# Expert results added to the residual by DMA, in place of a gather stage

### What does this kernel compute?

```python
def _L1_ffn_ref(x, Wg, bg, W1, b1, W2, b2):
    B, S, D, E, H, K = (4, 512, 256, 8, 512, 2)
    gate_scores = x @ Wg + bg
    _, idx = jax.lax.top_k(gate_scores, K)
    mask = jax.nn.one_hot(idx, E, dtype=x.dtype).sum(axis=-2)
    ...
    h = jax.nn.gelu(jnp.einsum('td,edh->teh', xf, W1) + b1[None], approximate=False)
    y = jnp.einsum('teh,ehd->ted', h, W2) + b2[None]
    out = jnp.einsum('ted,te->td', y, mf)
    return out.reshape(Bv, Sv, Dv)
...
x = x + _L1_ffn_ref(_layernorm(x, axis=-1)[None], L1_ffn_Wg, ...)[0]
```

### What does the change do?

The residual is stored into `sums_out`, and each result tile is added to it by an indirect DMA of GpSimd (`compute_op=ALU.add`). Each row of `exp_rows` now carries its node's number behind its 256 values (264 elements a row), and that column is the index of the add. Two adds are in flight: each waits for the one two before it. A tile of padding rows follows each expert's rows, so that adds of different experts to the same node never overlap; padding rows are added to spare rows past the nodes. There are 212 tiles. Rows and results have a ring of four buffers, and a tile's buffer is loaded anew when its add has landed. The gather stage is gone; at the end two plain DMAs copy `sums_out` to the output, each one half.

```diff
-CAP = NP + P
-TILES = 2 * NT + X
-RING = 7
+CAP = NP + 2 * P
+TILES = 2 * NT + 2 * X
+RING = 4
...
-    x3_rows = dram("x3_rows", [NP, D])
-    exp_rows = dram("exp_rows", [X * CAP + X * P, D])
-    y_rows = dram("y_rows", [TILES * P, D])
+    sums_out = dram("sums_out", [NP + 2 * P, D])
+    exp_rows = dram("exp_rows", [X * CAP + X * P, EXT])
...
-                        act.activation(moved[:, b, :].rearrange("p (k c) -> p k c", k=HALVES), sums[:, :, ds(t * P, P)], ACT.Copy).then_inc(moved_done, 1)
+                        act.activation(moved[:, b, 0:D].rearrange("p (k c) -> p k c", k=HALVES), sums[:, :, ds(t * P, P)], ACT.Copy).then_inc(moved_done, 1)
+                        act.activation(moved[:, b, D:D + 1].bitcast(I32), token_i[:, ds(t, 1)], ACT.Copy).then_inc(moved_done, 1)
...
-                        v.tensor_scalar(mask_all[:, ds(t, 1), :].rearrange("p o x -> p (o x)"), rank[:, b, :], 2.0, None, ALU.is_lt)
...
-                        v.tensor_copy(place_all[:, ds(t, 1), :].rearrange("p o x -> p (o x)"), place[:, b, :]).then_inc(place_step, 1)
...
-                    for e in range(X):
-                        pool.indirect_dma_start(out=exp_rows[:, :], in_=zeros[:, :], in_offset=None,
-                                                out_offset=bass.IndirectOffsetOnAxis(ap=fill[:, e:e + 1], axis=0)).then_inc(zeros_out, 16)
+                    for k in range(2):
+                        for e in range(X):
+                            pool.indirect_dma_start(out=exp_rows[:, :], in_=blank[:, k, e, :], in_offset=None,
+                                                    out_offset=bass.IndirectOffsetOnAxis(ap=fill[:, k, e:e + 1], axis=0)).then_inc(zeros_out, 16)
...
-            rows = at(st, "s11_rows", [P, 2, D])
+            rows = at(st, "s11_rows", [P, RING, EXT])
...
-            y = at(st, "s11_y", [P, 2, D])
+            y = at(st, "s11_y", [P, RING, D])
...
+            def copy_out(eng, k):
+
+                for b in range(2):
+                    eng.wait_ge(y_out[b], 16 * (TILES // 2))
+                half = slice(k * (NP // 2), (k + 1) * (NP // 2))
+                eng.dma_start(out[half, :].rearrange("(q r) d -> q (r d)", r=16),
+                              sums_out[half, :].rearrange("(q r) d -> q (r d)", r=16)).then_inc(copied, 16)
+                eng.wait_ge(copied, 32)
...
+                    with sp.Fori(0, TILES // RING - 1) as i:
+                        for s in range(RING):
+                            sp.wait_ge(turned, i * RING + s + 3)
+                            sp.sem_inc(load_go, 1)
+                            sp.wait_ge(y_out[s % 2], 32 * i + 16 * (s // 2) + 16)
+                            sp.sem_inc(load_go, 1)
+                            load(i * RING + s + RING, s % 2, s)
+                    copy_out(sp, 0)
+
+                @block.gpsimd
+                def _(pool):
+                    def add_to_out(t, i, s):
+
+                        pool.wait_ge(y_done, t + 1)
+                        wait_past(pool, y_out[s % 2], i * 32 + s // 2 * 16)
+                        pool.sem_inc(out_go, 1)
+                        pool.indirect_dma_start(out=sums_out[:, :], in_=y[:, s, :], in_offset=None,
+                                                out_offset=bass.IndirectOffsetOnAxis(ap=rows[:, s, D:D + 1].bitcast(I32), axis=0),
+                                                compute_op=ALU.add).then_inc(y_out[s % 2], 16)
...
-                        wait_past(v, y_out[b], 16 * i)
-                        v.tensor_tensor(y[:, b, :], psY[b], b2_now[:, b, :], ALU.add).then_inc(y_done, 1)
+                        wait_past(v, y_out[s % 2], r * 32 + s // 2 * 16 - 32)
+                        v.tensor_tensor(y[:, s, :], psY[b], b2_now[:, b, :], ALU.add).then_inc(y_done, 1)
```

More of the change, by code:

```diff
@@ L1479, in gnn_kernel @@
         b2 = at(ctx, "exp_b2", [P, X, D])
-        slots = at(ctx, "slots", [P, NT, 2], I32)
         tile_row = at(ctx, "tile_row", [1, TILES], I32)
@@ L1485, in gnn_kernel @@
         count = at(scores_of, "count", [P, X])
-        mask_all = at(scores_of, "mask_all", [P, NT, X])
-        place_all = at(scores_of, "place_all", [P, NT, X])
         exp_in = sem("exp_in")
@@ L1514, in gnn_kernel @@
             place = at(st, "s9_place", [P, 2, X])
+            slots = at(st, "s9_slots", [P, NT, 2], I32)
             both = at(st, "s9_both", [P, 2, 1])
@@ L1517, in gnn_kernel @@
             staged = at(st, "s9_staged", [P, 2, 2], I32)
-            moved = at(st, "s9_moved", [P, 2, D])
+            moved = at(st, "s9_moved", [P, 2, EXT])
+            token_i = at(st, "s9_token_i", [P, NT], I32)
             psX = [bank(st, f"s9_psX{b}", D) for b in range(2)]
@@ L1542, in step @@
                         sp.wait_ge(x3_done, t + 1)
-                        sp.dma_start(x3_rows[ds(t * P, P), :], x3[:, b, :]).then_inc(x3_out[b], 16)
+                        sp.dma_start(sums_out[ds(t * P, P), :], x3[:, b, :]).then_inc(x3_out[b], 16)
                     load(0, 0)
@@ L1578, in scatter @@
                     def scatter(t, b):
-                        pool.wait_ge(moved_done, 2 * t + 2)
+                        pool.wait_ge(moved_done, 3 * t + 3)
                         pool.sem_inc(scatter_go, 1)
@@ L1588, in _ @@
                                        base=0, pattern=[[1, P]], channel_multiplier=-1).then_inc(const_i, 1)
+                    pool.iota(token_i[:, :], pattern=[[P, NT]], base=0, channel_multiplier=1).then_inc(const_i, 1)
                     pool.wait_ge(const, 3)
@@ L1635, in move @@
                         act.activation(staged[:, b, :], slots[:, ds(t, 1), :].rearrange("p o j -> p (o j)"), ACT.Copy).then_inc(moved_done, 1)
-                        act.activation(moved[:, b, :].rearrange("p (k c) -> p k c", k=HALVES), sums[:, :, ds(t * P, P)], ACT.Copy).then_inc(moved_done, 1)
+                        act.activation(moved[:, b, 0:D].rearrange("p (k c) -> p k c", k=HALVES), sums[:, :, ds(t * P, P)], ACT.Copy).then_inc(moved_done, 1)
+                        act.activation(moved[:, b, D:D + 1].bitcast(I32), token_i[:, ds(t, 1)], ACT.Copy).then_inc(moved_done, 1)
                     hold(0, 0)
                     hold(1, 1)
+                    act.wait_ge(const_i, 4)
+                    for b in range(2):
+                        act.activation(moved[:, b, D + 1:EXT], window[:, 0:EXT - D - 1], ACT.Copy)
                     exp_below(0, 0)
@@ L1746, in assign @@
                         if not isinstance(t, int) or t > 0:
-                            v.wait_ge(place_step, 5 * t)
+                            v.wait_ge(place_step, 4 * t)
                         v.tensor_tensor(place[:, b, :], psC[b][:, 0:X], count[:, :], ALU.add).then_inc(place_step, 1)
                     def count_on(t, b):
-                        v.wait_ge(place_step, 5 * t + 1)
+                        v.wait_ge(place_step, 4 * t + 1)
                         v.tensor_tensor(count[:, :], count[:, :], psC[b][:, X:2 * X], ALU.add).then_inc(place_step, 1)
-                        v.tensor_copy(place_all[:, ds(t, 1), :].rearrange("p o x -> p (o x)"), place[:, b, :]).then_inc(place_step, 1)
                     def of_chosen(t, b):
-                        v.wait_ge(place_step, 5 * t + 3)
+                        v.wait_ge(place_step, 4 * t + 2)
                         v.tensor_tensor(place[:, b, :], place[:, b, :], mask[:, b, :], ALU.mult).then_inc(place_step, 1)
                     def two_places(t, b):
-                        v.wait_ge(place_step, 5 * t + 4)
+                        v.wait_ge(place_step, 4 * t + 3)
                         v.tensor_reduce(both[:, b, :], place[:, b, :], AX.X, ALU.add)
@@ L1764, in note @@
                     def note(t, b):
-                        v.wait_ge(place_step, 5 * t + 5)
+                        v.wait_ge(place_step, 4 * t + 4)
                         v.sem_inc(noted_go, 1)
@@ L1811, in last_places @@
                         note(t, b)
-                    v.wait_ge(const_i, 3)
+                    v.wait_ge(const_i, 4)
                     v.tensor_scalar(lower[:, :, :], lower_i[:, :, :], 0.5, None, ALU.is_gt).then_inc(const, 1)
@@ L1836, in gnn_kernel @@
         with ExitStack() as st:
-            zeros = at(st, "s10_zeros", [P, D])
+            blank = at(st, "s10_blank", [P, 2, X, EXT])
+            rest = at(st, "s10_rest", [P, 2, EXT])
             line_i = at(st, "s10_line_i", [P, 1], I32)
+            rest_i = at(st, "s10_rest_i", [P, 2], I32)
             line = at(st, "s10_line", [P, 1])
+            fill = at(st, "s10_fill", [P, 2, X], I32)
+            row_i = at(st, "s10_row_i", [P, 2, X], I32)
+            row = at(st, "s10_row", [P, 2, X])
+            in_gap = at(st, "s10_in_gap", [P, X])
             tile_i = at(st, "s10_tile_i", [1, TILES], I32)
-            fill = at(st, "s10_fill", [P, X], I32)
             many_i = at(st, "s10_many_i", [P, X], I32)
@@ L1845, in gnn_kernel @@
             shift = at(st, "s10_shift", [P, X])
```

(158 more changed lines are left out.)

### What does the profiler show before the change?

How to read it: one execution, slowest core, us unless ns; L and a number is a source line. 1 busy time by engine, 2 the same in 40 slices (tenths; PEclk the granted TensorE clock), 3 DMA queues, 4 the chain that set the end, 5 groups by cost and what they waited for, 6 DMA issues and landing times. The chain is left out here.

```text
span 8830.3 us, 130762 instructions
## 1 busy us (share of the span) xinstructions
PE 5512.2 (62%) x27158; PEld 4591.0 (52%) x27158; DVE 4255.3 (48%) x12806; ACT 2168.1 (25%) x5921; POOL 3974.6 (45%) x4739
## 2 busy tenths in 40 slices
PE   9745555555555799943455555555555556689960
PEld 4334455554555699931344444444444444479960
DVE  5534444444444433355455555555555567733332
ACT  3200000000000133321222222222223234456640
POOL 1266666666666210013555555555555537700026
PEclk9866666666666899977666665666656565589985
DMA  7722222222222111146322222322222223322235
GB/s 298 270 86 86 85 86 86 85 87 86 85 86 85 55 53 52 51 132 181 83 80 80 80 80 76 83 81 78 76 81 82 80 92 111 109 72 70 70 102 177
DMA packets 432705, 856.27 MB, mean 97 GB/s; under 512 B 99091, under 2 KB 278627, under 8 KB 419078
## 3 DMA queue, kind: packets, MB, share of 16 engines
q0 software_dynamic: 179568, 497.45, 20.1%
q1 hardware_dynamic: 210614, 228.31, 8.2%
q10 hardware_dynamic: 42336, 128.87, 3.9%
HBM read 615.20 MB, written 239.07 MB: 97 GB/s over the span
## 5 line engine op out<-in xcount | busy, mean ns | idle before, releaser
L1190 PE MATMUL s_part<-s_pick,s_scaled 128*128 128x128 f32 x6656 | 1601.7, 405 | 1151.9 <-DVE s_scaled L1346 870.7
L1069 POOL DMA_INDIRECT s_rows<-xp_table,s_index x1664 | 1603.0, 963 | 1429.8 <-DVE s_scaled L1346 931.1
L352 PE MATMUL s_part<-s_pick,s_rows 128*128 128x128 f32 x6656 | 1468.8, 389 | 1145.3 <-DVE s_pick L360 769.2
L1190 PEld LDWEIGHTS s_part<-s_pick,s_scaled 128*128 128x128 f32 x6656 | 1334.8, 290 | 1387.6 <-DVE sums L1361 789.1
L323 POOL DMA_INDIRECT s_rows<-rel_table,s_staged x1664 | 1576.2, 947 | 987.0 <-issue 435.9
L352 PEld LDWEIGHTS s_part<-s_pick,s_rows 128*128 128x128 f32 x6656 | 1266.4, 278 | 1348.3 <-DVE s_pick L360 907.9
L1361 DVE SCALAR_TENSOR_TENSOR sums<-sums,s_old_share,s_part 128x256 f32 x1666 | 795.1, 477 | 1223.8 <-DMA xp_table<-s_xp 640.5
L373 DVE TENSOR_TENSOR sums<-sums,s_part 128x256 f32 x1666 | 702.0, 421 | 1291.1 <-issue 750.1
L1103 ACT ACTIVATE s_apart<-window,s_local 128x128 f32<-128x128 f32 x1664 | 531.6, 390 | 2050.4 <-PE s_part L1190 1199.6
L1346 DVE TENSOR_TENSOR s_scaled<-s_rows,s_share 128x256 f32<-128x256 f32 x1664 | 687.7, 413 | 66.5 <-issue 66.5
L360 DVE TENSOR_SCALAR s_pick<-window,s_local,s_weight 128x128 f32<-128x128 f32 x1669 | 592.7, 355 | 143.8 <-issue 90.7
(11 more groups left out here) (306 smaller groups left out, 6455.9 us busy)
## 6 DMA issues: line engine op xcount, KB each, us to landing
rel_table<-s_rows ACTq DMA_DIRECT2D x98, 1024.0 KB
s_rows<-rel_table,s_staged POOLq DMA_INDIRECT x1664
s_rows<-xp_table,s_index POOLq DMA_INDIRECT x1664
s_rows<-exp_rows SPq DMA_DIRECT2D x204, 128.0 KB, 2.0
y_rows<-s_y SPq DMA_DIRECT2D x204, 128.0 KB, 1.7
s_x<-in_x SPq DMA_DIRECT2D x196, 128.0 KB
s_mid<-mid_rows SPq DMA_DIRECT2D x98, 256.0 KB
x_rows<-s_x SPq DMA_DIRECT2D x196, 128.0 KB
```

The source lines that it names most:

```text
L352: mm = pe.matmul(part[s % PARTS][:, k, :], rows[:, s, k * P:(k + 1) * P], pick[:, s % PICKS, :], start=True, stop=True)
L1069: pool.indirect_dma_start(out=rows[:, b * BATCH + s, :], out_offset=None, in_=xp_table[:, :], in_offset=bass.IndirectOffsetOnAxis(ap=index ...
L1190: mm = pe.matmul(part[s % 4][:, k, :], scaled[:, s % SCALED, k * P:(k + 1) * P], pick[:, s % (2 * GRP), :], start=True, stop=True)
```

### How long did it take before?

| | |
|---|---|
| time, median of 3 runs | 8841.79 us (8813.45 to 8852.08) |
| the profiled execution's own time | 8832.09 us |
| its span | 8830.3 us, mean granted TensorE clock 0.707 |
| busy over the span | TensorE 62%, VectorE 48%, ScalarE 25%, GpSimd 45% |
| data moved, first slice of 40 | 298 GB/s |
| data moved, mean over the span | 97 GB/s |
| routing stage, 7340 to 7460 us | TensorE busy 78.61 of 120 us, VectorE 86.94, GpSimd 95.28, clock 0.50 |
| expert stage, 8000 to 8530 us | TensorE busy 530.00 of 530 us, VectorE 200.94, ScalarE 351.46, clock 1.00, 70 GB/s |
| gather stage, 8530 to 8830 us | TensorE 4.22 of 300 us, VectorE 84.52, GpSimd 189.82, 173 GB/s |

### Did it help?

The kernel now needs 1.9% more time.

The kernel with the change takes 8998.46 us (median of 8 runs, 8967.8 to 9043.49), the one before 8836.25 us beside it: ratio 1.0187, 95% interval 1.0165 to 1.0209. It is slower by 162 us, where +60 us had been forecast.

A forecast was written before the change was run, and what follows sets the result against it. The prediction took TensorE to bound the expert stage, at 3.72 us a tile. It summed -200 us without new waits, +240 for the loop and +20 for the clock to +60, so 8900 us, range 8720 to 9060.

The forecast's parts named there:

- The sum without new waits: Whole kernel: gather stage removed, copy, eight more tiles, blank scatters and routing, -292 + 60 + 30 + 12 - 10 = -200 us.
- the preparation: Before the expert stage: eight more blank scatters and a longer vector chain, about 12 us more.
- 10 gained in routing: Routing stage: two small vector operations fewer per tile, perhaps 10 us less.
- The loop: Expert stage: load of tile t+4 waits for tile t's add; 2.25 us too much per two tiles, 240 us.
- The add: Expert stage, inside the loop: a gather's 3.7 us plus reading the target, estimated at 4.4 us.
- Semaphore hops and issues: Expert stage, inside the loop: about 0.75 us beside the load's 2.0 us and the add.
- The clock: Expert stage: TensorE idle over a fifth of the time, lower granted clock stretches transposes and second products, some 20 us.
- That the add lands like a lone scatter: Expert stage: add lands in 3.0 us, loop costs 90 us, kernel near 8730 us; faster by over 0.5% had chance 0.32.

### Why the direction was right and the size was not

**Main cause.** The change made the load of tile t+4 wait until the adding DMA of tile t has landed, because the add takes its index from a column of the rows that the load overwrites. That closes a loop of latencies: load, transpose, second product, bias, GpSimd's issue, add, SyncE's issue, load. It takes 10 to 11.5 us for two tiles (11.0 on average), where TensorE alone needs 7.44. The expert stage went from 769.6 to 1179.1 us (30 us of that are eight more tiles). With the index column copied aside, so that the load no longer waits for that add, and all adds left as they were, the stage took 801.7 us and the kernel 8647.78 us in place of 8998.46. So this one wait costs about 350 us by the kernels' times and 377 by the stage in two profiles, and without it the change would be 2.1% faster than the kernel before, not 1.9% slower.

**The sum without new waits** said -200 us: the gather stage's 292 us, less 60 for a copy of 12.8 MB, 30 for eight tiles, 12 for the preparation, and 10 gained in routing. Measured: -293.4, +42.6, +30, +17.1 and +0.5, in all -203; the kernel with the index aside is 185 us faster than the one before. (The 30 is eight tiles at 3.73 us.) Right to 3 us, but by luck, since its errors cancel: the copy ran at 299 GB/s with each byte counted once (12.8 MB in 42.6 us), the better end of the 43 to 86 us that I had allowed; the preparation cost 5 us more; two fewer vector operations a tile bought nothing in routing, whose length is the same to 0.5 us.

**The loop** was found from the diff, and the slack it had to fit into, 4.9 us from the end of a tile's bias to the transpose of the tile four on, was read rightly. The direction was right, and 8998 us lies inside the range of 8720 to 9060, but the change cost 162 us and not 60. The step that failed is the loop's price, put at 240 us, with 20 more for the clock. The add was estimated at 4.4 us, a gather's 3.7 and a surcharge for reading its target; it landed after 3.9 us at the median (3.6 to 4.5), and after 3.72 to 3.84 in the rounds read here. Semaphore hops and issues were put at 0.75 us; they take about 1.9: 0.86 from the bias to GpSimd's start, 0.88 from the landing to SyncE's load, 0.12 before TensorE. So the path measured 7.7 us in place of 7.15 (0.86 + 3.76 + 0.88 + 2.08 + 0.12, in a round at full clock, with products of constant tiles holding the clock up). The transpose, second product and bias inside the loop took 2.78 us there, where the slack had left 7.44 - 4.9 = 2.54 for them. Together that round was 10.49 us against 7.44, an excess of 3.05, not 2.25, times 106 about 320 us in place of 240. The add was taken too long and the hops too short, by 0.6 and 1.1 us; the hops won, and the slower work of TensorE came on top.

**The clock** was put at 20 us. After a wait of 2 us the granted clock stood at 0.56 to 0.58 for about 4 us, and these are the microseconds of the transpose and the second product inside the loop. Holding it up with extra products gave back 35 us by the medians and 54 us in the stage. The Trainium skill, page "TensorE: Matmul & The Clock Gate", section "Part 1: The HAM clock gate", says that the throttled rate is the default and activity releases it. The windows agree with that rule: the low level follows an idle stretch, and full clock returns after products have run densely. They do not show which waits lower the clock: behind one of 2.0 us it fell in this kernel, and with plain scatters, whose longest was 2.3 us, it never did.

**That the add lands like a lone scatter**, put at 3.0 us, was the way in which it might have ended faster. It does not: with plain scatters by the same indices in place of the adds, which leaves out the sum, the landing was 2.5 us and the kernel took 8812.96 us, level with the one before to 0.2%. An add lands 1.3 to 1.4 us later than a scatter. The Trainium skill, page "DMA: Bandwidth & Descriptors", section "Anatomy of one DMA — SWDGE (gpsimd) path", gives about 2.0 us as the fixed cost of a DMA that GpSimd issues, whatever its size, with the moving of the bytes on top. The plain scatter's 2.5 us is near that; the add's 3.9 us is well above it, and that section has no figure for an add.

### What carries over to other kernels?

Before a ring of buffers is sized, write down for each slot what it waits for until it's free, and add up the latencies once around; the slack is the time of as many tiles as the ring has slots, less the time from a tile's transpose to the end of its bias (here 4 x 3.72 - 10.0 = 4.9 us). What holds a slot can be one small column: copying 128 indices aside (0.15 us on an engine with time to spare) freed the loads from waiting for the last add, a DMA of 3.9 us, and was worth 350 us. In such a sum each engine's step between a semaphore and its next DMA is a term of its own, 0.8 to 0.9 us here for GpSimd and for SyncE, whose load address comes from a table. Whether a deeper ring would have done as well as the copy was not tried.

### What did the runs show of the hardware?

- An indirect DMA of 128 rows of 1 KB that adds to memory takes GpSimd 1554 ns at the median and lands 3.6 to 4.5 us after its start, 3.9 at the median. Without the adding, the same scatter takes GpSimd 1052 ns and lands after 2.4 to 3.0 us, 2.5 at the median.
- 212 such adds beside a TensorE with no gap cost it nothing: 3.73 us a tile, as without them.
- Two plain DMAs, each half of a 12.8 MB copy in memory from rows of 16 KB, took 42.6 us: 299 GB/s with each byte counted once, at a DMA share of 0.92.
- With plain scatters TensorE's waits for a load averaged 1.4 us (longest 2.3), and the granted clock was 1.00 in all 445 windows of 2 us from 7850 to 8740 us. With the adds they averaged 1.9 us (longest 4.0), and the clock was under 0.9 in 101 of 560 windows, with a mean of 0.93 over the stage.
